# Neighbour words of a graph layer as 17-bit names in two bf16 parts, with 64-slot products and TensorE's first stage written out

### Which function is being tuned?

```python
h = jnp.maximum(_layernorm(x), 0.0)
i, j = edges[:, 0], edges[:, 1]            # edges = (src, dst), 150,000 of them
m_ij = relu(concat([h[i], h[j]]) @ W1 + b1) @ W2 + b2
m_ji = relu(concat([h[j], h[i]]) @ W1 + b1) @ W2 + b2
out = x + h + segment_sum(m_ij, i, N) + segment_sum(m_ji, j, N)
```

### Which lines change?

The word of a slot becomes its node's number, 17 bits, instead of an address in the table. As a float that number is cut into two parts: the low 8 bits, and the rest with a shift that keeps either part a bf16 number. VectorE, not GpSimd, multiplies the parts into `ids`, in two instructions ahead of the first stage. TensorE multiplies each half of 64 slots by itself, so `ids` needs no second copy for the other half: 16 products of 64x128 by 64x8 per chunk stand where 12 of 128x128 by 128x16 stood, and both parities of chunks share the two banks. TensorE's first stage has no loop any more.

```diff
-        part_f = sb("part_f", [P, 2, PARTS, NT], BF16)
+        part_f = sb("part_f", [P, NAME_PARTS, NT], BF16)
-        ids = sb("ids", [P, TILES, NCH, PARTS, 2, RANKS], BF16)
+        ids = sb("ids", [P, TILES, NCH, NAME_PARTS, RANKS], BF16)
...
 # GpSimd
-            def make_ids(n):
-                q = slice(n * ID_CHUNKS, (n + 1) * ID_CHUNKS)
-                for half in range(2):
-                    for part in range(PARTS):
-                        nc.gpsimd.tensor_tensor(ids[:, :, q, part, half, :], is_rank_of[:, :, q, :],
-                                                part_of[:, half, part, :, q].unsqueeze(3).to_broadcast([P, TILES, ID_CHUNKS, RANKS]),
-                                                ALU.mult).then_inc(ids_steps, 1)
-            pool.wait_ge(parts_copied, 2)
-            pool.wait_ge(is_rank_set, 1)
-            make_ids(0)
             for t in range(NCH):
                 node_slot(t)
-                if t + 1 < NCH // ID_CHUNKS:
-                    make_ids(t + 1)
...
 # ScalarE
-            for half in range(2):
-                nc.scalar.activation(part_f[:, half], part_i[:], ACT.Copy, scale=in_half[:, half:half + 1]).then_inc(parts_copied, 1)
+            nc.scalar.copy(part_f[:], part_i[:]).then_inc(parts_copied, 1)
...
 # VectorE, prologue (98 x 512 each); then the two products of 128 x 3136
+            step(vec.tensor_scalar(kept_cols(name_f), row_a[c98], HALF_RANGE, 256.0, ALU.is_ge, ALU.mult))
+            step(vec.scalar_tensor_tensor(out=kept_cols(name_f), in0=kept_cols(name_f), scalar=-HALF_RANGE, in1=row_a[c98],
+                                          op0=ALU.add, op1=ALU.add))
...
-            step(vec.scalar_tensor_tensor(out=kept_cols(own_f), in0=kept_cols(own_f), scalar=1.0, in1=is_word[kept],
-                                          op0=ALU.add, op1=ALU.mult))
-            step(vec.tensor_scalar(own_f[c98], own_f[c98], -1.0, None, ALU.add))
+            step(vec.tensor_scalar(kept_cols(own_high), kept_cols(own_f), HALF_RANGE, 256.0, ALU.is_ge, ALU.mult))
+            step(vec.scalar_tensor_tensor(out=own_f[c98], in0=own_high[c98], scalar=0.5 - HALF_RANGE, in1=own_f[c98],
+                                          op0=ALU.add, op1=ALU.add))
+            step(vec.tensor_tensor(kept_cols(own_f), kept_cols(own_f), is_word[kept], ALU.mult))
+            step(vec.tensor_scalar(own_f[c98], own_f[c98], -0.5, None, ALU.add))
...
+            step(vec.tensor_scalar(part_i[:, 0, :], names, 0xFF, None, ALU.bitwise_and))
+            vec.tensor_scalar(part_i[:, 1, :], names, 8, 8, ALU.arith_shift_right, ALU.logical_shift_left).then_inc(parts_set, 1)
...
+            ids_of = ids[:].rearrange("p t c i r -> p (t c) i r")
+            for part in range(NAME_PARTS):
+                vec.tensor_tensor(ids_of[:, :, part, :], is_rank[:], each(part_f[:, part, :], RANKS), ALU.mult).then_inc(ids_steps, 1)
...
 # TensorE
-                    need(pe, n_nbr_set, t - 1)
+                    if t == 0:
+                        pe.wait_ge(ids_steps, NAME_PARTS)
+                    need(pe, n_nbr_set, t)
                     for i in range(TILES):
-                        for part in range(PARTS):
-                            last = mm(N_NBR[u][:, i * 2 * RANKS:(i + 1) * 2 * RANKS], hot[u][:, i, :],
-                                      ids[:, i, bass.ds(t, 1), part, :, :].rearrange("p o h r -> p (o h r)"),
-                                      start=(part == 0), stop=(part == PARTS - 1))
+                        for part in range(NAME_PARTS):
+                            for half in range(2):
+                                q = slice(half * SLOTS, (half + 1) * SLOTS)
+                                last = mm(N_NBR[half][:, (u * TILES + i) * RANKS:(u * TILES + i + 1) * RANKS], hot[u][q, i, :],
+                                          ids[q, i, t, part, :], start=(part == 0), stop=(part == NAME_PARTS - 1))
...
-            for t in range(IDS_MADE + 4):
+            for t in range(NCH + 2):
                 node_slot(t // 4, t % 4)
-            slot_loop(pe, node_slot, (IDS_MADE + 4, NCH - 2), 4)
-            slot_loop(pe, node_slot, (NCH - 2, NCH + 2), 4)
```

More of the change, by code:

```diff
@@ L25 @@
 PARTS = 3
+NAME_PARTS = 2
+HALF_RANGE = 65536.0
 EPS = 1e-5
@@ L117, in gnn_layer @@
         rank_slot = sb("rank_slot", [P, TILES, NCH])
-        part_i = sb("part_i", [P, PARTS, NT], I32)
-        part_f = sb("part_f", [P, 2, PARTS, NT], BF16)
-        in_half = sb("in_half", [P, 2])
+        name_i = sb("name_i", [P, TILES, NCH], I32)
+        part_i = sb("part_i", [P, NAME_PARTS, NT], I32)
+        part_f = sb("part_f", [P, NAME_PARTS, NT], BF16)
         is_rank = sb("is_rank", [P, NT, RANKS], BF16)
-        ids = sb("ids", [P, TILES, NCH, PARTS, 2, RANKS], BF16)
+        ids = sb("ids", [P, TILES, NCH, NAME_PARTS, RANKS], BF16)
         counts = sb("counts", [P, 8])
@@ L178, in gnn_layer @@
         row_f = piece(R * SLOTS)
+        name_f = piece(R * SLOTS)
         own_f = piece(R * SLOTS)
+        own_high = piece(R * SLOTS)
         dl_kept = piece(R * SLOTS)
@@ L273, in gnn_layer @@
         alone = by_window()
-        ids_words = ids[:].rearrange("p t c i h r -> p (t c i h r)").bitcast(F32)
+        ids_words = ids[:].rearrange("p t c i r -> p (t c i r)").bitcast(F32)
         equal, equal_sum = (ids_words[:, n * R * WIN:(n + 1) * R * WIN].rearrange("p (g q) -> p g q", g=R) for n in range(2))
@@ L300, in gnn_layer @@
         bank = [bank_pair[b // 2][:, b % 2, :] for b in range(8)]
-        N_TURN, N_MT, N_HID, N_MSG, N_NBR = bank[0], bank[1], bank[2:4], bank[4:6], bank[6:8]
+        N_TURN, N_MT, N_HID, N_MSG, N_NBR, N_NBRS = bank[0], bank[1], bank[2:4], bank[4:6], bank[6:8], bank_pair[3]
         E_CAT, E_HID, E_MSG, E_SUM = bank[0], bank[1], bank[2:4], bank_pair[2:4]
@@ L426, in gnn_layer @@
         B2_DONE = 12
-        FIELDS = 4
+        FIELDS = 5
+        FIELD_BANKS = (0, 1, 2, 3, 7)
         DEAL1 = range(4, 16)
@@ L431, in gnn_layer @@
         LEFT_AT = 40
-        ID_CHUNKS = 7
-        assert NCH % ID_CHUNKS == 0
-        IDS_MADE = 20
         WORDS_OUT = range(44, 56)
@@ L612, in _ @@
                            allow_small_or_imprecise_dtypes=True).then_inc(consts, 1)
-            nc.gpsimd.iota(first_own[:], [[PAIR, R // 2], [D, 2]], base=ROW * CHUNK, channel_multiplier=ROW * CHUNK,
+            nc.gpsimd.iota(first_own[:], [[1, R]], base=0, channel_multiplier=CHUNK,
                            allow_small_or_imprecise_dtypes=True).then_inc(consts, 1)
@@ L623, in _ @@
                     in_=code_at[:, i:i + 1], in_offset=None).then_inc(start_put, 16)
-            is_rank_of = is_rank[:].rearrange("p (t c) r -> p t c r", t=TILES)
-            part_of = part_f[:].rearrange("p h i (t c) -> p h i t c", t=TILES)
             pool.wait_ge(runs_set, 1)
@@ L753, in _ @@
             act.wait_ge(weights_in, ALL_WEIGHTS)
-            for n, to in enumerate((idx, dl_slot, own, rank_slot)):
+            for n, to in enumerate((name_i, rank_slot, idx, dl_slot, own)):
                 act.wait_ge(fields_turned, n + 1)
-                nc.scalar.copy(to[:].rearrange("p t c -> p (t c)"), bank[n][:, 0:NT]).then_inc(fields_copied, 1)
+                nc.scalar.copy(to[:].rearrange("p t c -> p (t c)"), bank[FIELD_BANKS[n]][:, 0:NT]).then_inc(fields_copied, 1)
             act.wait_ge(parts_set, 1)
-            for half in range(2):
-                nc.scalar.activation(part_f[:, half], part_i[:], ACT.Copy, scale=in_half[:, half:half + 1]).then_inc(parts_copied, 1)
+            nc.scalar.copy(part_f[:], part_i[:]).then_inc(parts_copied, 1)
             def relu_node(t, half):
@@ L789, in node_slot @@
                     nc.scalar.copy(n_row[w][:].rearrange("p i (b r) -> p i b r", r=RANKS)[:, :, 0:PAIR // RANKS:PAIR // RANKS - 1, :],
-                                   N_NBR[1 - u][:, 0:R * RANKS].rearrange("p (i o r) -> p i o r", o=2, r=RANKS)).then_inc(n_nbr_set, 1)
+                                   N_NBRS[:, :, (1 - u) * TILES * RANKS:(2 - u) * TILES * RANKS].rearrange("p o (i r) -> p i o r", r=RANKS)).then_inc(n_nbr_set, 1)
                 if not isinstance(t, int) or 2 <= t <= NCH + 1:
@@ L917, in _ @@
             step(vec.memset(over_upto[:], 0.0))
-            step(vec.tensor_scalar(in_half[:, 0:1], lane[:], float(SLOTS), None, ALU.is_lt))
-            step(vec.tensor_scalar(in_half[:, 1:2], lane[:], float(SLOTS), None, ALU.is_ge))
             step(vec.memset(counts[:, 3:8], 0.0))
@@ L977, in _ @@
                                           op0=ALU.mult, op1=ALU.add))
+            step(vec.tensor_scalar(kept_cols(name_f), row_a[c98], HALF_RANGE, 256.0, ALU.is_ge, ALU.mult))
+            step(vec.scalar_tensor_tensor(out=kept_cols(name_f), in0=kept_cols(name_f), scalar=-HALF_RANGE, in1=row_a[c98],
+                                          op0=ALU.add, op1=ALU.add))
             step(vec.tensor_copy(kept_cols(dl_half), dl_of[kept]))
```

(49 more changed lines are left out.)

### What did one profiled run look like?

The page is one execution under the profiler, slowest core; times in us unless marked ns, Lnnn a source line. Parts: engine busy times, 40 slices in busy tenths (PEclk is TensorE's granted clock), DMA queues, the critical chain, the costliest instruction groups (busy, mean ns, idle before and its releaser), DMA issues.

```text
span 1291.1 us, 27639 instructions
## 1 busy us (share of the span) xinstructions
PE 915.7 (71%) x8262; PEld 553.7 (43%) x8262; DVE 833.9 (65%) x1618; ACT 535.9 (42%) x1111; POOL 815.2 (63%) x808
## 2 busy tenths in 40 slices
PE   0001576799799999959875098888888888888821
PEld 0001232345445555525443076655655555555620
DVE  7499966988888888878503065665566565555521
ACT  0001454677567777747622033333333333333400
POOL 2401699647337777736366777777777777777741
PEclk9999986899989999969957589999999999999955
DMA  7100233555445565525412477777777777777620
GB/s 255 25 0 28 62 128 109 182 182 184 144 162 186 187 203 198 190 93 175 164 45 13 78 239 231 215 208 218 219 213 212 210 207 217 214 207 209 196 62 9
DMA packets 126743, 202.66 MB, mean 157 GB/s; under 512 B 27949, under 2 KB 41104, under 8 KB 126608
## 3 DMA queue, kind: packets, MB, share of 16 engines
q1 hardware_dynamic: 103442, 182.31, 42.0%
q0 software_dynamic: 22368, 19.74, 9.8%
q10 hardware_dynamic: 896, 0.20, 0.1%
HBM read 114.65 MB, written 87.51 MB: 157 GB/s over the span
## 4 chain that ended last, share of the span: by engine, by line
PE 32%; POOL 31%; issue 16%; DVE 13%; DMA 5%; ACT 2%; SPq 0%; DVEq 0%; ACTq 0%; POOLq 0%
POOL shared L695 22%; PE bank_pair L1363 7%; PE bank_pair L1369 7%; PE bank_pair L1349 6%; PE bank_pair L1341 4%; PE bank_pair L1357 4%; POOL out_dram L700 3%; DMA shared<-table,idx 2%; POOL ids L645 1%; DVE shared L956 1%; DVE shared L954 1%; DVE hot L1166 1%; POOL l_ends L650 1%; PE bank_pair L1419 1%; POOL shared L650 1%
## 5 line engine op out<-in xcount | busy, mean ns | idle before, releaser
L695 POOL DMA_INDIRECT shared<-table,idx x392 | 393.9, 1005 | 126.6 <-issue 114.0
L637 POOL TENSOR_TENSOR n_xh<-nx,n_row 128x512 f32<-128x512 f32 x98 | 125.9, 1285 | 146.4 <-DVE hot L1166 90.1
L1227 DVE TENSOR_TENSOR shared<-bank_pair,shared 128x256 f32<-128x256 f32 x98 | 41.6, 424 | 186.7 <-ACT shared L849 186.7
L767 ACT ACTIVATE n_hid<-bank_pair,b1c 128x512 f32<-128x512 f32 x196 | 133.6, 683 | 39.3 <-PE bank_pair L1369 39.3
L845 ACT COPY shared<-bank_pair 128x512 f32<-128x512 f32 x98 | 57.3, 585 | 199.3 <-PE bank_pair L1411 195.4
L1407 PE MATMUL bank_pair<-shared 128*64 128x64 f32 x1568 | 116.5, 230 | 17.7 <-DVE shared L1208 12.8
L1369 PE MATMUL bank_pair<-n_hT,w1s 64*128 64x512 f32 x392 | 117.9, 680 | 11.4 <-ACT n_hT L782 11.4
L1363 PE MATMUL bank_pair<-n_hid,w2d 128*64 128x512 f32 x392 | 119.7, 655 | 0.3 <-ACT n_hid L767 0.3
L1407 PEld LDWEIGHTS bank_pair<-shared 128*64 128x64 f32 x1568 | 102.9, 143 | 26.7 <-issue 18.4
L1341 PE MATMUL bank_pair<-ident,n_row 128*128 128x128 f32 x392 | 68.4, 300 | 63.5 <-DVE n_row L1161 63.2
L1424 PE MATMUL bank_pair<-shared,w1x 128*128 128x512 f32 x196 | 111.8, 654 | 0.7 <-ACT shared L845 0.7
(11 more groups left out here) (296 smaller groups left out, 1700.8 us busy)
## 6 DMA issues: line engine op xcount, KB each, us to landing
shared<-table SPq DMA_DIRECT2D x99, 288.0 KB, 3.1
table<-n_row SPq DMA_DIRECT2D x98, 288.0 KB, 2.8
out_dram<-shared SPq DMA_DIRECT2D x99, 256.0 KB, 2.0
nx<-in_x_dram SPq DMA_DIRECT2D x98, 256.0 KB, 2.7
out_dram<-n_out SPq DMA_DIRECT2D x98, 256.0 KB, 2.0
shared<-out_dram SPq DMA_DIRECT2D x98, 256.0 KB
shared<-window_dst SPq DMA_DIRECT2D x98, 128.0 KB
shared<-table,idx POOLq DMA_INDIRECT x392
```

What stands on the lines that cost most here:

```text
L637: nc.gpsimd.tensor_tensor(n_xh[t % BB][:].rearrange("p (i o) d -> p i (o d)", o=2), nx[t % BB][:].rearrange("p (i o) d -> p i (o d)", o=2) ...
L695: pool.indirect_dma_start(out=rows[t % GB][:, i, :], out_offset=None, in_=T_words, in_offset=bass.IndirectOffsetOnAxis(ap=idx[:, i, t:t + ...
L767: nc.scalar.activation(n_hid[:, half], N_HID[half][:], ACT.Relu, bias=b1c[:]).then_inc(n_hid_set, 1)
```

### How fast was the old version?

| what | value |
|---|---|
| time, median of 3 (lowest to highest) | 1290.41 us (1284.44 to 1295.6) |
| profiled execution, its time / its span | 1292.83 us / 1291.1 us |
| prologue, up to the first `n_row` of DVE | about 0 to 138 us |
| first stage (98 chunks) | about 138 to 638 us |
| left-over edges, then second stage to the end | about 638 to 1291 us |
| 440 to 500 us: PE, DVE, ACT, POOL busy | 59.5, 51.4, 43.8, 46.4 of 60 us, granted clock 1.00 |
| `ids` on POOL (L645) | 84 instructions, 54.9 us busy |
| names products on PE (L1349) | 1176 matmuls and as many weight loads of 96 ns (median) |
| register operations on PE's sequencer ahead of them | 864, the first at 277.6 us |
| gathers of the second stage on POOL (L695) | 392, 393.9 us busy, 1005 ns each |

### Did it help?

Change in run time: -4.5%.

| | median us (lowest to highest) | ratio to before, 95% interval |
|---|---|---|
| before | 1293.01 (1284.44 to 1297.78), 4 runs | |
| after | 1232.31 (1232.12 to 1232.82), 4 runs | 0.9545 [0.9515, 0.9574] |

The kernel became faster by 4.5%, 60.7 us by the medians and as much by the spans of the profiled executions (1291.1 and 1230.4 us). Three marks in each trace, and its end, cut the span: the first `n_row` of VectorE, the first instruction of the block that VectorE does between the chunks 19 and 20, and the last `n_out`. Every duration in the table is the distance between two such marks, from start to start.

The account below looks back on a forecast made before the run. The first stage was taken as bound by GpSimd up to chunk 12 and TensorE from 24, the second by GpSimd's gathers. 1290 - 27 - 6 - 28 + 9 = 1238 us, 8 times in 10 between 1216 and 1262.

Parts of the forecast that it names:

- The late chunks: First stage, TensorE-bound chunks 24 to 97: from 4.5 to between 4.0 and 4.15 us each, 74 x 0.38 = 28 us saved.
- milder rival: First stage, written-out code: TensorE waiting for its longer code costs part of the 28 us; no separate chance given.
- The early chunks: First stage up to chunk 12, paced by GpSimd: removing its ids saves 27 us, plus about 6 in chunks 0 to 3.
- the two terms, 6 and 27: About 6 us from VectorE operations stretched in chunks 0 to 3; 9 x 3.0 = 27 us from chunks 4 to 12.
- A step that missed inside this term: GpSimd, chunks 4 to 12: six ids instructions take 54.9/14 = 3.9 us of 7.1, so the rest needs 3.2.
- The added work: VectorE ahead of the first chunk: two ids instructions, 2 x 3.4 us, and about 2 us of small ones.
- What should add nothing: First stage on TensorE: sixteen products of 64 rows take under 0.5 us and add nothing.
- The forecast's rival: First-stage half-height products don't overlap: 2.9 us a chunk, kernel about 1400 us; slower by over 1% was given 0.03.
- The second stage: After the first stage: bound by GpSimd's gathers, keeps its length, so the first stage's gain arrives whole.

### Why was the prediction right?

The forecast was 1238 us; 1232.31 us was measured, 60.7 less than before. Two causes make the gain: 32.1 us came from taking away the places in `ids` that TensorE computed from the loop's register, and 37.3 us from taking the making of `ids` off GpSimd; 8.1 us of added work on VectorE and 0.6 in the rest go against them. The first cause was measured alone, the second on top of the first.

**The late chunks.** The forecast said: TensorE sets the pace from chunk 24 on, the name products take too long only inside the loop, beside register operations; written out, 4.5 us a chunk become 4.0 to 4.15, 28 us in all. Measured: 4.00 us, and 32.1 us over the chunks 20 to 97. With the first stage written out and nothing else changed, the kernel before fell from 1290.2 to 1257.3 us. With the loop kept and only the computed place in `ids` replaced by a constant, it fell to 1256.9. So the computed place is the cause, with its 864 register operations of 46 ns, and neither the loop nor the width of the names. The timeline of PE in the kernel before shows what it did to the twelve products of two neighbouring chunks, 0.46 us in written-out code:

```profile
286.74 1.61 PE L1349 MATMUL bank_pair<-ids,hot 128*128 x12
...
291.42 0.93 PE L1349 MATMUL bank_pair<-ids,hot 128*128 x12
```

The twelve operations of a chunk are 12 x 46 ns = 0.55 us by themselves; the products grew by 0.47 us in one chunk of a pair and by 1.15 in the other. Why the two differ stays open, and so does whether the operations or the operand addressed by them held the products up. Spread over the 72 chunks of the loop, the 32.1 us are 0.45 us a chunk.

The 9.06 us of a pair from which the 28 us were worked out are at the long end: later in the loop VectorE's `n_out` stands 8.88 and 8.98 us apart over two chunks. The forecast's milder rival, TensorE waiting for its longer code, does not show: written out, the chunks 20 to 97 took 353.0 us, in the loop without computed places 353.4. And TensorE set the pace only before. At 4.00 us a chunk it is busy 60.0 of 60 us, yet with all name products made twice the chunks stayed 4.00 us apart.

**The early chunks.** The forecast said: GpSimd's ids set the pace up to chunk 12, and stretch VectorE before that; without them 27 + 6 = 33 us go. Measured: 37.3 us over the chunks 0 to 19. By the starts of GpSimd's `n_xh`, chunks 0 to 3 went from 24.4 to 15.9 us and chunks 4 to 12 from 65.9 to 36.1, so the two terms, 6 and 27, came out at 8.5 and 29.8. With the stage written out and GpSimd making only the first of its 14 groups, the chunks 0 to 19 shrank from 113.8 to 77.7 us and the time from 1257.3 to 1222.1. GpSimd's full row reaches VectorE by a chain: `n_xh` frees the buffer of x for the load four chunks on, and VectorE's sum `n_sum` waits for that load. Here `n_xh` ended at 209.87 us, the load was issued at 210.06, and the sum started at 213.12. The timeline of DVE in the kernel before:

```profile
213.12 0.69 DVE L1134 TENSOR_REDUCE n_sum<-nx 128x8 f32<-128x512 f32 x1 [3.59 <-DMA nx<-in_x_dram]
...
215.12 5.31 DVE L1166 TENSOR_TENSOR hot<-dl_slot,node_row 128x512 bf16<-128x512 f32 x1
```

and that of POOL:

```profile
215.45 1.27 POOL L637 TENSOR_TENSOR n_xh<-nx,n_row 128x512 f32<-128x512 f32 x1
216.68 3.21 POOL L645 TENSOR_TENSOR ids<-is_rank,part_f 128x224 bf16<-128x224 bf16 x6
```

`hot`, 0.68 us elsewhere, takes 5.31 here: GpSimd works from 215.45 to 219.89, and `hot` ends 0.54 us later. It reads both of its inputs from SBUF. An earlier group of ids shows that this matters. The timelines of POOL and of DVE in the kernel before, from 153.47 us on:

```profile
153.47 4.57 POOL L645 TENSOR_TENSOR ids<-is_rank,part_f 128x224 bf16<-128x224 bf16 x6
158.01 1.73 POOL L637 TENSOR_TENSOR n_xh<-nx,n_row 128x512 f32<-128x512 f32 x1
```

```profile
153.99 0.68 DVE L1172 TENSOR_TENSOR n_out<-bank_pair,n_xh 128x512 f32<-128x512 f32 x1
154.59 0.67 DVE L1148 TENSOR_REDUCE n_var<-n_sq 128x8 f32<-128x512 f32 x1
...
156.56 1.06 DVE L1161 SCALAR_TENSOR_TENSOR n_row<-n_cen,n_inv 128x512 f32<-128x512 f32 x1
157.54 1.06 DVE L1166 TENSOR_TENSOR hot<-dl_slot,node_row 128x512 bf16<-128x512 f32 x1
```

`n_out`, whose other input comes from PSUM, and `n_var`, with one input in all, keep their 0.68 us; `n_row` and `hot`, with two inputs from SBUF, take 1.06. The Trainium skill, "SBUF — State Buffer", section "SBUF: two separate sides", says that an instruction of VectorE with two SBUF inputs and one of GpSimd that reads SBUF exclude each other, while the loser "fully blocks"; the trace agrees on which instructions are slowed, and with the 5.31 us of a `hot` that ends only after GpSimd is done. What decides who is held, the records don't tell: `hot` starts 0.33 us ahead of `n_xh`, and it is `hot` that waits. How much of the 37.3 us came by this and how much by GpSimd's own row was not isolated.

**A step that missed inside this term.** The forecast took the ids of one chunk for 54.9/14 = 3.9 us and so the rest of GpSimd's work for 3.2, though for the late chunks it gave the same sum and two gathers about 4. Instructions of one engine overlap in their records: in the chunks 5 to 11 the six of a chunk stand in 3.2 us from first start to last end, and the rest needs 3.98 us (its row after the change). That the total came out near all the same was luck: the forecast let TensorE and VectorE bound the chunk at 4.1, and 3.98 lies just under that. The error showed when the narrow ids were put back on GpSimd: 4.5 us a chunk were expected, 5.46 came.

**The added work.** The forecast had 9 us on VectorE ahead of the first chunk; 8.1 were measured. The two products take 3.42 us each, in bf16 no less than `is_rank` with its float inputs. The kernel with one group on GpSimd and no names on VectorE has a prologue 8.1 us shorter than the kernel after and is 10 us faster in all.

**What should add nothing.** Sixteen products of half height take 0.36 us a chunk, under the 0.5 forecast from the second stage's 24 in 0.53. Making all of them twice left the time at 1233.1 us. The forecast's rival, 0.18 us apiece and about 1400 us in all, would have needed products that don't overlap; by its own numbers, 98 x (2.9 - 0.5) us on top of 1238, it should have read about 1470.

**The second stage** was forecast to keep its length: with the left-over edges 652.4 us before, 653.0 after, within the 648.7 to 654.7 that the six other profiles scatter over. That GpSimd's gathers bound it, the forecast's reason, was not tested.

The narrower names themselves bring time only by where their ids are made: they cut the work to a third, 2 instructions for 6, which lets VectorE do it in 6.8 us. With wide names and a written-out stage the late chunks are just as fast.

### What carries over to other kernels?

Look for register operations beside small matmuls in a hardware loop: an operand whose place was computed from the loop's register stretched twelve products from 0.46 us to 0.93 and 1.6, and a constant place or written-out code took that away, while the loop itself was free. Work put on an engine "in its idle time" holds up the others once its row is full, so add up the row from start to start, not from mean durations. A matmul engine that reads 60.0 us busy of 60 can still hold waits inside its rows; doubling a cheap part of its work shows whether it does.

### What did the runs show of the hardware?

Sixteen products of 64x128 by 64x8 in bf16 lie within 0.36 us, though each lasts 163 ns by the record, and sixteen more add only 0.20 us, so one follows the other about every 13 ns. Twelve of 128x128 by 128x16 lie within 0.46 us at 169 ns each, which is one about every 26 ns. With a place computed from a register, and so a register operation of 46 ns for each, the twelve took 0.93 and 1.6 us. An operation of VectorE over 128 x 3136 elements took 3.42 us both as the comparison of float inputs that makes `is_rank` and as the product of bf16 inputs that makes `ids`, so the smaller type gave nothing there. Beside GpSimd's `ids` and `n_xh`, VectorE's instructions with two SBUF inputs took 0.75 to 5.31 us for 0.68; those with one SBUF input kept their 0.68.
